# Transposed embeddings stored slot by slot: contiguous copies, dots that read their slots a batch apart

**Profiler page.** How to read it: one execution, slowest core, us unless ns; L and a number is a source line. 1 busy time by engine, 2 the same in 40 slices (tenths; PEclk the granted TensorE clock), 3 DMA queues, 4 the chain that set the end, 5 groups by cost and what they waited for, 6 DMA issues and landing times.

```text
span 116.7 us, 3352 instructions
## 1 busy us (share of the span) xinstructions
PE 92.2 (79%) x1450; PEld 77.1 (66%) x1450; DVE 52.1 (45%) x111; ACT 66.1 (57%) x96; POOL 76.0 (65%) x82
## 2 busy tenths in 40 slices
PE   0049999999999589897537795999789995639992
PEld 0027786686687367676427675998679994629992
DVE  3079938977977939933260120025201330105301
ACT  5089599999999997619643340265006851402040
POOL 6777868777777777877777777777677674000000
PEclk9999999999999999999995997699958999996898
DMA  1899259998687711011121121121122122000000
GB/s 42 216 360 382 76 92 321 354 352 279 247 240 184 270 48 45 22 44 52 45 67 51 45 67 55 46 67 51 51 58 60 45 59 59 6 0 6 0 0 1
DMA packets 7454, 13.02 MB, mean 112 GB/s; under 512 B 2736, under 2 KB 4528, under 8 KB 7440
## 3 DMA queue, kind: packets, MB, share of 16 engines
q1 hardware_dynamic: 5200, 8.22, 21.5%
q0 software_dynamic: 2240, 4.59, 13.7%
HBM read 12.81 MB, written 0.00 MB: 110 GB/s over the span
## 4 chain that ended last, share of the span: by engine, by line
POOL 63%; issue 20%; PE 10%; DMA 2%; POOLq 1%; DVE 1%
POOL got L217 62%; PE hid L474 2%; PE gram L446 2%; PE tail L484 2%; DMA got<-in_tbl,idx 2%; PE hid L484 2%; POOLq L96 1%; PE tail L492 1%; PE emb L460 1%; POOL upper L211 0%; DVE et L345 0%; DVE h2t L340 0%; PE emb L434 0%; POOL upper L207 0%; POOL ident L209 0%
## 5 line engine op out<-in xcount | busy, mean ns | idle before, releaser
L217 POOL DMA_INDIRECT got<-in_tbl,idx x70 | 74.0, 1058 | 21.2 <-issue 21.2
L417 PE MATMUL emb<-hot,hi 128*128 128x512 f32 (+1 forms) x84 | 27.2, 434 | 8.3 <-ACT hi L228 7.0
L334 DVE TENSOR_SCALAR hot<-sids,rowid 128x512 fp32r<-128x512 int16 (+1 forms) x68 | 26.8, 461 | 4.1 <-DMA sids<-in_small_ids 3.8
L417 PEld LDWEIGHTS emb<-hot,hi 128*128 128x128 f32 x84 | 16.6, 209 | 15.3 <-issue 7.0
L238 ACT ACTIVATE et<-emb 128x512 f32<-128x512 f32 (+1 forms) x17 | 19.2, 1193 | 9.8 <-PE emb L434 9.7
L423 PE MATMUL emb<-hot,lo 128*128 128x512 f32 (+1 forms) x84 | 23.2, 399 | 0.0
L446 PE MATMUL gram<-et 128*26 128x26 f32 x1024 | 12.8, 193 | 7.6 <-issue 5.8
L423 PEld LDWEIGHTS emb<-hot,lo 128*128 128x128 f32 x84 | 16.6, 205 | 3.1
L328 DVE TENSOR_TENSOR lo<-raw,hi 128x1024 fp32r<-128x1024 f32 (+2 forms) x11 | 12.9, 1176 | 11.3 <-ACT hi L228 11.3
L446 PEld LDWEIGHTS gram<-et 128*26 128x26 f32 x1024 | 10.7, 105 | 10.3 <-issue 7.5
L434 PE MATMUL emb<-ident,got 128*128 128x128 f32 x70 | 11.6, 293 | 6.5 <-DMA got<-in_tbl,idx 5.0
(11 more groups left out here) (27 smaller groups left out, 39.1 us busy)
## 6 DMA issues: line engine op xcount, KB each, us to landing
raw<-in_small SPq DMA_DIRECT2D x7, 512.0 KB, 6.8
sids<-in_small_ids SPq DMA_DIRECT2D x10, 128.0 KB, 4.7
raw<-in_small SPq DMA_DIRECT2D x2, 640.0 KB, 6.1
got<-in_tbl,idx POOLq DMA_INDIRECT x70, 3.3
w1s<-in_w SPq DMA_DIRECT2D x1, 768.0 KB, 7.8
raw<-in_small SPq DMA_DIRECT2D x2, 256.0 KB, 4.8
w2s<-in_w SPq DMA_DIRECT2D x1, 512.0 KB, 8.8
idx<-in_ids SPq DMA_DIRECT2D x1, 54.0 KB, 1.8
```

The lines of the kernel that those rows point to most:

```text
L217: pool.indirect_dma_start(got[:, c, q - FULL, :], None, tables[ORDER[q]][:, :], bass.IndirectOffsetOnAxis(idx[:, c, ORDER[q]:ORDER[q] + 1], 0)
L334: nc.vector.tensor_scalar(hot[:, n % HOTS, 0:WIDTH[t]], sids[:, t % RAWS, COLS[t]], rowid[:, KINDS.index(CHUNKS[t]), ch:ch + 1], None, ALU ...
L417: nc.tensor.matmul(bank[:, 0:WIDTH[t]], hi[:, t % SPLITS, ch * D:(ch + 1) * D], hot[:, (DONE[t] - CHUNKS[t] + ch) % HOTS, 0:WIDTH[t]], sta ...
```

**Starting point.**

| what | before |
|---|---|
| median of 3 runs | 118.99 us |
| profiled execution, its time / its span | 118.46 us / 116.7 us |
| TensorE matmul busy | 92.2 us (79%) |
| TensorE weight load busy | 77.1 us (66%) |
| VectorE busy | 52.1 us (45%) |
| ScalarE busy | 66.1 us (57%) |
| GpSimd busy | 76.0 us (65%) |
| the chain that ended last | GpSimd 63%, issue 20%, TensorE 10% of the span |

**Computes.**

```python
e = jnp.stack([tbl_0[ids[:, 0]], ..., tbl_26[ids[:, 26]]], axis=1)      # 512 x 27 x 128
dot = jnp.einsum('bnd,bmd->bnm', e, e)
z = dot.reshape(512, 27 * 27)[:, idx]                                    # the 351 pairs i < j
h = jnp.concatenate([z, dense_ctx], axis=1)
h = jnp.maximum(h @ W_top1 + b_top1, 0.0)                                # 367 -> 512
h = jnp.maximum(h @ W_top2 + b_top2, 0.0)                                # 512 -> 256
y = h @ W_top3                                                           # 256 -> 1
```

**Modification.** The tile `et` changes its order from sample, slot to slot, sample. The copies into it write runs of neighbouring samples instead of elements 27 floats apart; the dots read their 26 slots at a stride of the batch, 512 floats (2048 bytes), where they were contiguous. The matmuls, their number, their order and all waits are the same.

```diff
-        et = sb("et", [P, BATCH, NF])
+        et = sb("et", [P, NF, BATCH])
...
         def group_views(c, g):
             slots = GROUPS[c][g]
-            return (et[:, c * P:(c + 1) * P, slots[0]:slots[-1] + 1].rearrange("p b q -> p q b"),
+            return (et[:, slots[0]:slots[-1] + 1, c * P:(c + 1) * P],
                     emb[USE[c, g] % EBANKS][:, 0:len(slots) * P].rearrange("p (q b) -> p q b", b=P))
...
             def copy_small(t):
                 act.wait_ge(hot_used, DONE[t])
-                nc.scalar.activation(et[:, COLS[t], t], emb[USE[t] % EBANKS][:, 0:WIDTH[t]], ACT.Copy).then_inc(emb_copied, 1)
+                nc.scalar.activation(et[:, t, COLS[t]], emb[USE[t] % EBANKS][:, 0:WIDTH[t]], ACT.Copy).then_inc(emb_copied, 1)
...
                         last = nc.tensor.matmul(
                             gram[s * LANES:s * LANES + ND, g // 16, g % 16 * ND:(g % 16 + 1) * ND],
-                            et[:, b, 0:ND], et[:, b, 1:NF], start=True, stop=True)
+                            et[:, 0:ND, b], et[:, 1:NF, b], start=True, stop=True)
```

**Forecast.** GpSimd's gathers were taken to bound the kernel late on, with a serial tail behind them. 118.99 us, minus 0.13 for the last copy, plus 1.6 for slower dots, gave about 120.5 us, range 118.4 to 125.0.

**After the run.** Run time went up by 5.2%.

The changed kernel takes 126.27 us, median of four runs (124.31 to 127.76), against 118.79 us (118.56 to 119.32); the ratio is 1.052, interval 1.040 to 1.064. Four more runs on another chip gave 125.64 us (125.38 to 125.81) against 117.38 us (116.08 to 122.65), ratio 1.080, interval 1.073 to 1.086. The kernel before wanders by some microseconds from one execution to the next, so the difference is sure, its size only to a few per cent; the ratios leave disturbed executions out, the medians don't.

The account below looks back on a forecast made before the run.

Parts of the forecast that it names:

- dots three times as long: Upper end of the range, in the tail: 4.7 us more there and some lag from the blocks before, 125.0 us.
- No part of the diff touches the gathers, so the front of the chain stays; only the tail can move.: GpSimd's gathers, about 1.25 us apiece until 97.04 us, were to keep their times; only the serial tail behind them could change.
- worth nothing at the end: Copies into et: some 0.5 us saved on each of about 25, nearly all before 98 us, where gathers set the pace.
- The dots' own length: Last 256 dots in the tail: strided reads assumed to take about twice as long, 4.7 us; cost taken as 1.6 us.
- slower dots would swallow that wait: Tail's dots: 1.92 us of TensorE waiting partly absorbed; cost 0.3 us if all is swallowed, 2.4 us if none.
- The last copy: Last VectorE copy into et in the tail: 0.28 us contiguous instead of 0.41 us, a gain of 0.13 us.

**Why the prediction had the direction and not the size or the main cause.**

The forecast was slower, 120.5 us with a range up to 125.0 us; the medians were 126.27 and 125.64 us. Both medians lie above the range's top, and one of the first four executions (124.31 us) lies inside it. The loss was 7.5 us by the medians, 6.2 by the ratio (8.3 on the second chip by the medians), where 1.5 was forecast. That the range came so near is luck: its top stood for dots three times as long, 4.7 us more in the tail, and the tail took 0.6 us more (20.28 instead of 19.66 us from the last gather's start to the end).

- **The step that failed: "No part of the diff touches the gathers, so the front of the chain stays; only the tail can move."** The main cause of the outcome is that GpSimd issues its gathers later. The last of 70 starts at 103.62 us instead of 97.04 us, 6.58 of the 7.2 us between the traced spans; 4.87 us of it are there by the 31st gather (50.52 us instead of 45.65). The diff doesn't touch them, but it changes the rhythm of the engine that disturbs them. With short copies ScalarE delivers the high part of each small table sooner, VectorE's subtraction of 1.23 us, which needs it, comes every 3.69 us instead of 4.20 where VectorE doesn't wait, and there every second gather starts inside it and runs 1.80 us instead of 0.94 or 1.09. Before 40 us 7 gathers take over 1.4 us, where one did. With the contiguous copies and dots that read neighbouring floats, so that no operand is strided, the kernel took 122.92 us against 117.38 us; with VectorE's subtraction cut into pieces of 128x256 in the changed kernel it took 121.61 us instead of 125.64; with contiguous copies, contiguous dots and the pieces it took 118.06 us against 118.79. The same pieces in the kernel before gave nothing (118.62 against 118.79).
- **Faster copies "worth nothing at the end"** was the same mistake. The 0.5 us saved per copy did lie off the path, and were handed on to VectorE, where they did harm to the gathers.
- **The dots' own length** was mis-sized, though its term in the sum came out. They were assumed twice as long; the contiguous ones start 9.2 ns apart (222 in 2.04 us), the strided ones 24.2 ns (256 in 6.19 us), 2.6 times. But the 1.92 us in which TensorE had waited amid the dots, for nothing that the profile shows, disappeared whole and not in part, so the tail's dots grew by 1.90 us where 1.6 was forecast. The reading that slower dots would swallow that wait was right; that the term came so near was luck, as two misses of size cancelled.
- **A term that was missing: what strided dots do to others.** While they run, ScalarE and VectorE nearly stop: a ScalarE pass over 128x1280 takes 3.26 us beside strided dots, 2.6 us of them overlapped, and 1.26 us beside contiguous ones. On top of contiguous copies, strided dots delayed the last gather by 1.0 us (102.59 to 103.62 us), which with 1.8 us more for the tail (18.5 us from there to the end with contiguous dots, 20.3 with strided) makes the step from 122.92 to 125.64 us. Alone, with the scattered copies kept, they took the kernel to 123.56 us against 117.38. That is 6.2 us, and the contiguous copies alone cost 5.5, while the whole change cost 8.3 on that chip: the two effects don't add up, and how they overlap stays open.
- **A part that came back unforeseen:** the layers of the tail took 10.76 us instead of 11.97, with the granted clock at 1.00 instead of 0.82.
- **The last copy** shrank from 0.41 to 0.29 us as forecast; of these 0.12 us the way from the last gather to the dots shows 0.07.

The Trainium skill's page "SBUF — State Buffer", section "SBUF: two separate sides", says that a DMA issued from GpSimd needs its descriptors written through ports that it shares with VectorE, and that a VectorE instruction in a two-port mode, or one with two inputs in SBUF against a GpSimd instruction that reads SBUF, holds the shared ports for its whole length. The subtraction here has two inputs in SBUF, and the gathers caught by it end about 0.9 us after it, as if held so; that the ports are what holds them no run here shows. The same section says that TensorE, ScalarE and VectorE's own ports never wait on one another. This trace differs, by the 3.26 us against 1.26, and the measurement decides.

**What to carry to other kernels.**

An engine off the critical path sets the rhythm of others. When one is made faster, look at which engine waited for it, what that one shares with the engine on the path, and whether the path's short instructions will now start inside its long ones; a long instruction that holds such short ones can be cut first (here the pieces gave the changed kernel 4.0 us and cost the kernel before nothing, 118.62 against 118.79 us). And before a layout is turned around to make writes contiguous, count the readers: here 27 ScalarE copies gained some 0.6 us each where nothing held them up, while 1024 matmuls with both operands strided ran up to 2.6 times as long and held up the other engines too.

**What the runs showed that was not expected.**

- Strided TensorE reads stall the other engines. Two such passes at the same point of the kernel, ScalarE over 128x1280, took 1.26 us beside contiguous dots and 3.26 us beside strided ones; a copy of 128x512 took up to 3.79 us instead of 1.2. A stride of 128 floats did it as one of 512 did (the last 256 dots 6.29 and 6.19 us). By what means they stall them, no run here shows.
- The length of strided dots doesn't follow TensorE's clock. The last 256 took 6.19 us in a stretch granted 1.00 and 6.31 us in one granted 0.73. The Trainium skill's page "SBUF — State Buffer", section "Door 1: The DMA port swizzle", says that reads that change their 16-byte line at every element pay a penalty; a time that is the same at both strides and doesn't follow the array's clock agrees with it. The rows, changed kernel, first and second execution:

```profile
108.00:114.20 6.20, 6.18 (x257) 6.15 (x257) 0.00 (x0) 0.08 (x1) 0.00 (x0) 1.00 0.02 5
```

```profile
106.90:113.20 6.30, 6.30 (x257) 6.25 (x257) 0.00 (x0) 0.18 (x1) 0.00 (x0) 0.73 0.01 3
```

- A long run of short VectorE instructions back to back can hold a gather as well. In the kernel before:

```profile
44.35 5.75 DVE L334 TENSOR_SCALAR hot<-sids,rowid 128x512 fp32r<-128x512 int16 x17
...
47.24 2.99 POOL L217 DMA_INDIRECT got<-in_tbl,idx  x1 [0.30 <-issue]
```

The gather ends at 50.23 us, just after the run does (50.10 us), though gathers at 44.06 and 45.65 us passed through the same run in 1.29 and 1.28 us. One gather of 3.0 to 4.4 us that starts inside this run, between 42 and 48 us, stands in six of the eight traces; in two there is none, the changed kernel's second and that of the changed kernel with pieces. Why one is let through and the next not stays open.
